# The first group's gate product moved from behind W_r to behind u, with its roundings and splits ahead of the convolution

### What is the reference?

```python
# hawk, H = 384
gate = xn @ Wg.T;  u = xn @ Wi.T
y  = causal_depthwise_conv4(u, conv_w) + conv_b
ig = sigmoid(y @ lru_Wi.T + lru_bi);  rg = sigmoid(y @ lru_Wg.T + lru_bg)
alpha = exp(-8 * softplus(lam) * rg)
xbeta = sqrt(1 - alpha**2 + 1e-6) * ig * y
h[t] = alpha[t] * h[t-1] + xbeta[t]
hawk = (gelu(gate) * h) @ Wo.T
# rwkv, x_prev is xn one token earlier
xr = mu_r * xn + (1 - mu_r) * x_prev;  xk = mu_k * xn + (1 - mu_k) * x_prev
rwkv = sigmoid(xr @ W_r.T) * (relu(xk @ W_k.T)**2 @ W_v.T)
```

### What was edited?

TensorE's order in group A becomes u, gate, k, r, input gate. The gate's product is put into psB, which is free at that point, and r's into psA, behind the reading of u. The waits that guard psA and psB follow. ScalarE rounds xt and Wg right after it has taken xt, ahead of u, and then prepares Exp, loads Gelu's table, takes the gate, rounds lru_Wi, squares k, takes r and rounds lru_Wg. VectorE splits xt and Wg between the mixing for k and the mixing for r, and the steps that begin the softplus come after the first part of the convolution's taps.

```diff
-        gate_psum = [psA, psA]
+        gate_psum = [psB, psA]
         k_psum = [psC, psB]
-        r_psum = [psB, psA]
+        r_psum = [psA, psA]
@@ project_gate
                     pe.wait_ge(xt_hi_ready, 1)
+                    pe.wait_ge(xt_taken, XT_A)
                 for c in range(KH):
-                    if g == A:
-                        pe.wait_ge(u_taken[c], 1)
-                    else:
+                    if g == B:
                         pe.wait_ge(rg_taken[c], 1)
@@ project_r
                     pe.wait_ge(w_loaded["W_r"], 16)
-                    pe.wait_ge(xt_taken, XT_A)
+                    pe.wait_ge(u_taken[0], 1)
+                    pe.wait_ge(u_taken[1], 1)
@@ input_gate
-                    pe.wait_ge(r_taken, 1)
+                    pe.wait_ge(gate_taken, 1)
@@ recurrence_gate
-                    pe.wait_ge(gate_taken, 1)
+                    pe.wait_ge(r_taken, 1)
+                    pe.wait_ge(u_taken[2], 1)
@@ TensorE
                 project_u_half(1, k)
+            project_gate(A)
             project_k(A)
             project_r(A)
-            project_gate(A)
             input_gate(A)
@@ ScalarE
                 take_xt_half(1, k)
+            round_xt_A()
+            round_weight("Wg")
+            act.wait_ge(p_loaded, 16)
+            for c in range(KH):
+                take_u(A, c)
             preload_table(ACT.Exp, 1)
             act.wait_ge(setup_dve, 1)
             nc.scalar.activation(sp[:, 1, :], sp[:, 0, :], ACT.Exp).then_inc(setup_act, 1)
-            act.wait_ge(p_loaded, 16)
-            for c in range(KH):
-                take_u(A, c)
-            round_xt_A()
-            round_weight("Wg")
+            preload_table(ACT.Gelu, 2)
+            gelu_gate(A)
+            round_weight("lru_Wi")
             square_k(A)
-            round_weight("lru_Wi")
             tanh_receptance(A)
             round_weight("lru_Wg")
-            preload_table(ACT.Gelu, 2)
-            gelu_gate(A)
             round_weight("Wi")
@@ VectorE
             mix_k(A)
+            split_xt(A)
+            split_weight("Wg")
             mix_r(A)
-            tap(A, 2, 0)
-            softplus_begin()
-            tap(A, 2, 1)
-            for n in (1, 0):
+            for n in (2, 1, 0):
                 tap(A, n, 0)
                 tap(A, n, 1)
             tap(A, 2, 2)
-            split_xt(A)
+            softplus_begin()
             tap(A, 1, 2)
-            split_weight("Wg")
             tap(A, 0, 2)
```

### What does the profiler show before the change?

How to read it: one execution, slowest core, us unless ns; L and a number is a source line. 1 busy time by engine, 2 the same in 40 slices (tenths; PEclk the granted TensorE clock), 3 DMA queues, 4 the chain that set the end, 5 groups by cost and what they waited for, 6 DMA issues and landing times.

```text
span 99.6 us, 897 instructions; the slowest of 8 cores (98.9 to 99.6 us)
## 1 busy us (share of the span) xinstructions
PE 94.3 (95%) x298; PEld 63.3 (64%) x298; DVE 63.1 (63%) x108; ACT 56.9 (57%) x76; POOL 16.7 (17%) x29
## 2 busy tenths in 40 slices
PE   3999899999999999999999999999999999999960
PEld 3998774436888888888548888888634443444310
DVE  0476399999997377943899999700029963912230
ACT  5130679987677487668899290898499730000000
POOL 3000003899987500000000000000000000000000
PEclk9999988888888888888888888888888888888887
DMA  2978999300000033000000000000000000022023
GB/s 62 231 174 300 358 298 359 118 0 3 7 0 0 0 72 138 3 0 0 0 0 0 7 0 0 0 0 0 0 0 0 0 0 0 0 105 81 25 105 105
DMA packets 3140, 6.36 MB, mean 64 GB/s; under 512 B 448, under 2 KB 704, under 8 KB 3136
## 3 DMA queue, kind: packets, MB, share of 16 engines
q1 hardware_dynamic: 3136, 6.31, 20.0%
HBM read 5.26 MB, written 1.05 MB: 63 GB/s over the span
## 4 chain that ended last, share of the span: by engine, by line
PE 77%; DVE 12%; DMA 6%; SPq 1%; ACT 1%; issue 0%; DVEq 0%
PE psA L287 31%; PE psB L287 27%; PE psB L459 6%; PE psC L459 6%; DMA z<-weights 6%; DVE y L715 5%; PE psC L287 4%; DVE xk L696 1%; DVE xr L696 1%; DVE xt_lo L680 1%; PE psC L328 1%; DVE w_lo L673 1%; SPq L259 1%; DVE xr L689 1%; ACT xt L506 1%; DVE acc L745 0%
## 5 line engine op out<-in xcount | busy, mean ns | idle before, releaser
L715 DVE SCALAR_TENSOR_TENSOR y<-u,par,y 128x512 f32<-128x512 f32 x18 | 12.6, 747 | 3.6 <-ACT y L526 3.6
L579 ACT ACT_TABLE_LOAD x9 | 11.5, 1283 | 0.9 <-PEq L924 0.7
L866 POOL TENSOR_SCALAR sp<-sp 128x3 f32<-128x3 f32 x6 | 9.3, 1558 | 0.5
L827 DVE TENSOR_TENSOR a<-a,y 128x512 f32<-128x512 f32 x3 | 1.9, 692 | 9.9 <-ACT a L574 9.9
L287 PE MATMUL psA<-y_hi,w_hi 128*128 128x512 f32 x18 | 7.9, 439 | 0.0
L287 PE MATMUL psA<-y_hi,w_lo 128*128 128x512 f32 x18 | 7.8, 433 | 0.0
L287 PE MATMUL psB<-ident 128*128 128x128 f32 x24 | 5.4, 413 | 1.5 <-POOL minus_half L878 1.5
L287 PE MATMUL psA<-xt,z 128*128 128x256 f32 x24 | 6.1, 408 | 0.4 <-ACT xt L506 0.3
L459 PE MATMUL psB<-z,w_full 128*128 128x512 f32 x12 | 6.5, 699 | 0.0
L459 PE MATMUL psC<-z,w_full 128*128 128x512 f32 x12 | 6.5, 699 | 0.0
L287 PEld LDWEIGHTS psB<-ident 128*128 128x128 f32 x24 | 5.1, 323 | 1.5 <-POOL minus_half L878 1.5
(11 more groups left out here) (112 smaller groups left out, 188.5 us busy)
## 6 DMA issues: line engine op xcount, KB each, us to landing
x_in<-x SPq DMA_DIRECT2D x4, 256.0 KB, 6.6
x_in<-x_t SPq DMA_DIRECT2D x2, 512.0 KB, 7.4
z<-weights SPq DMA_DIRECT2D x2, 384.0 KB, 6.5
w_full<-weights SPq DMA_DIRECT2D x3, 256.0 KB, 7.5
out_t<-acc SPq DMA_DIRECT2D x3, 256.0 KB, 2.2
a<-weights SPq DMA_DIRECT2D x1, 576.0 KB, 8.7
hb<-weights SPq DMA_DIRECT2D x1, 576.0 KB, 10.4
w_full<-weights SPq DMA_DIRECT2D x1, 384.0 KB, 10.6
```

Source lines behind the costliest of these rows:

```text
L579: nc.scalar.activation(table_probe[:, 1 + n:2 + n], table_probe[:, 0:1], function)
L715: V.scalar_tensor_tensor(out=y[:, c, :], in0=u[:, c, at:at + T], scalar=pcol("conv_w", c * TAPS + n), in1=y[:, c, :], op0=ALU.mult, op1=AL ...
L827: V.tensor_tensor(a2[B][:, c, :], a2[B][:, c, :], y[:, c, :], ALU.mult).then_inc(by_ready[c], 1)
L866: after(G.tensor_scalar(sp[:, 6, :], sp[:, 6, :], 1.0 / (2 * n + 1), None, ALU.add))
```

### What were the times without the change?

| what | value |
|---|---|
| time, median of 3 runs (lowest to highest) | 101.49 us (101.42 to 101.96) |
| the profiled execution: its own time, span of its slowest core | 101.4 us, 99.6 us |
| granted clock of the cores in it, over the whole span | 0.830 to 0.835 |
| granted clock, slowest core, up to 12 us / after 13 us | 1.00 / 0.81 |
| busy share of the span: PE, VectorE, ScalarE, GpSimd | 95%, 63%, 57%, 17% |
| waits of TensorE's matmuls in total | 1.5 us at the start, 0.3 us at 11 us |
| PE starts: k, r, gate, input gate of A, transposes of B, recurrence gate of A | 14.36, 18.56, 23.02, 27.87, 34.96, 35.91 us |
| ScalarE: last half of xt taken, first u taken | ends 11.48, starts 13.59 us |
| ScalarE: rounding of xt, of Wg, tanh of r | 1.09, 0.87, 1.03 us |
| VectorE, group B: statistics, variances, adding epsilon | 1.40, 0.38, 0.17 us |
| GpSimd: softplus steps, rstd of B | 16.50 to 32.74, 32.82 to 33.86 us |

### What was expected?

TensorE was taken to bound the kernel, its products running back to back after 14 us at a granted clock of 0.81. The sum was 101.5 + 1.05 (gate's later start) + 0.45 (transposes' wait) = 103.0 us, range 102.2 to 104.0.

### Did it help?

The kernel now needs 2.2% more time.

| | before | after |
|---|---|---|
| time, median of 4 runs each (lowest to highest) | 101.45 us (101.42 to 101.96) | 103.70 us (103.34 to 104.71) |
| profiled execution: its time, span of its slowest core | 101.4, 99.6 us | 103.34, 101.6 us |
| granted clock, mean over the span, by core | 0.830 to 0.835 | 0.831 to 0.835 |

The ratio is 1.0221, 95% interval 1.0123 to 1.0318: slower, by 2.25 us in the medians and 1.9 to 2.0 us in the two profiled executions. Whether it is slower by more than 2% the interval leaves open.

The account below looks back on a forecast made before the run.

Parts of the forecast that it names:

- The most that the change could win: TensorE's wait ahead of the gate's first product, the only one the change can remove: worth 0.26 us.
- The gate's start behind VectorE's splits of xt and Wg: TensorE after u: the gate waits for Wg's split, starts near 15.65 us; +1.05 us net, carried to the end.
- The second slip: TensorE's transposes for the second group wait for the last xn tiles, 0.2 to 1.0 us; taken as 0.45 us.
- A table load of 1.28 us on ScalarE for tanh behind Gelu: ScalarE's tanh after r: another table load of 1.28 us would push the wait ahead of the transposes further.
- The strongest way to the other side: TensorE's 1.3 us pause restores full clock for some 8 us, saving about 1.5 us: 101.3 us; faster given 0.06.

### Why was the prediction right in direction and time, and one term too small?

The kernel was forecast at 103.0 us, within 102.2 to 104.0; it took 103.7 us against 101.45, ratio 1.022 (1.012 to 1.032).

The main cause: from 11 us to the end TensorE has one pause of 0.26 us in the kernel before, and the change gave it two longer ones that nothing later absorbs. It waits 1.25 us for the split of Wg, because the gate now follows u and VectorE's mixing for k, split of xt and split of Wg end only at 15.49 us. And it stands 0.88 us longer ahead of the second group's transposes and loses 0.15 us within them, because r's product now ends at 28.97 us instead of 22.94, and behind it come, in order, ScalarE's tanh of r and rounding of lru_Wg, VectorE's split of it and statistics, and rstd, the second group's reciprocal standard deviation, which its normalised input xn needs; on TensorE only the input gate's product, and no longer the gate's as well, is left between r's product and the transposes to cover that. The traces of before and after, on one chip, count 1.10 us for the first, net, and 1.03 us for the second. With W_k put back ahead of the gate and lru_Wg rounded ahead of the tanh of r, the kernel is level with the one before (ratio 0.9988, 0.9959 to 1.0018), where the changed kernel had 1.0134 on the same chip, another than that of the result: there what these two edits give back is the whole loss. On the chip of the result they were counted, to 1.96 of the 2.0 us by which the span grew, and not taken away.

Point by point:

- The most that the change could win was put at 0.26 us, the delay of the gate's first product, though its weight load showed 1.08 us idle. The trace of the kernel before bears this out: its eight products of r, 0.525 us apart from 18.56 us on, end their row at 22.76, and the gate's first starts at 23.02. The kernel before with the splits made early, and TensorE's order kept, has a ratio of 0.9998 (0.9966 to 1.0029), so that nothing like 1 us was gained there; but its transposes wait 0.5 to 0.7 us for xn, and part of a gain may have gone into that wait.
- The gate's start behind VectorE's splits of xt and Wg was forecast at 15.65 us, a net loss of 1.05 us. It started at 15.55, in a trace 0.17 us ahead, and cost 1.10 us. This was read straight from durations on VectorE, which did not change with their new place.
- The second slip, TensorE's wait for xn ahead of the second group's transposes, was forecast by its right mechanism and mis-sized: 0.45 us was taken from a bracket of 0.2 to 1.0, below its middle and with no reason given, and it measured 1.03. The step that failed is the end of the row that leads to xn: split, statistics, rstd and a split of Wi were allowed to end anywhere from 35.5 to 36.3. rstd ended at 36.17, because VectorE's split of Wi ran beside it from 34.32 to 35.27 and stretched it from 1.04 to 1.68 us. With that split moved behind the normalisation rstd took 1.05 us and the kernel, on the other chip, 95.95 instead of 96.58 us. Without the 0.64 us of stretch the slip would have been some 0.4 us, by an estimate from these figures, which is what was forecast. In the kernel before the same split had ended ahead of rstd, so its row of 1.04 us was one without company.
- The Trainium skill, page "SBUF — State Buffer", section "SBUF: two separate sides", says that a VectorE operation with two SBUF inputs and a GpSimd operation that reads SBUF hold a shared pair of ports one at a time, for a whole instruction. The trace agrees in the main: rstd began 0.78 us before the split ended and took 0.64 us longer, a little less than the whole overlap.
- A table load of 1.28 us on ScalarE for tanh behind Gelu was named as a risk. It did not come: nine loads before, nine after.
- The strongest way to the other side was the full clock coming back after the pause, for a saving of about 1.5 us and a time of 101.3 us (the terms of the forecast give 103.0 - 1.5 = 101.5). On the chip of the result it did not: 0.81 in every stretch from 14 us on. On another chip, whose clock still stood at 1.00 when the pause came, it partly did: with a wait of 1.6 us ahead of the gate the clock stayed up until past 22 us instead of 16, and some 0.7 us came back by r's start. There the whole change cost 1.3%, and the time was level again (1.0007) with the second slip alone taken away, by rounding lru_Wg ahead of the tanh of r. The rest of that wait, 0.9 us, cost nothing either: with W_k put back too, TensorE came earlier but stood 0.4 us waiting for xn, and at the recurrence gate, which follows the transposes, that kernel was ahead of the one with the wait by 0.02 us only.
- The later softplus steps stand in the chain of waits of the changed kernel, ahead of rstd, and are not what made it late: they end 3.8 us before rstd starts, and with lru_Wg's rounding moved and those steps left where they are, xn came at 33.73 us on the other chip, against 36.20. Where the slip is gone they do set rstd again, as in the kernel before.

What stays open: how the loss divides between the two waits was counted from the two traces on the chip whose clock stays at 0.81, and no kernel with one of them taken away ran there. The experiments, all on the other chip, show the causes and that together they are all of it there, but their gains (0.8 us for W_k's place, 1.1 for lru_Wg's rounding, 1.3 for both) do not add up: the clock gives part of the first wait back, and xn, which the softplus steps then set, hides the rest. No trace of the kernel before was taken on that chip.

### What carries over to other kernels?

Before a product is moved ahead, add up what the engines ahead of it must still finish at its new place; here the product that was ready filled the time in which the other's operands were made. Then follow what stands behind the product that moved back: a rounding queued in order behind its reader held up the next group on two further engines. And read the duration of a small GpSimd operation together with what VectorE does beside it.

### What did the runs show of the hardware?

- rstd on GpSimd, 128x4 elements, took 1.04 or 1.05 us with VectorE idle beside it (five traces) and 1.68 us beside a VectorE subtraction of 0.95 us (two traces). A softplus step of 0.23 us took 1.00 us beside the same subtraction.
- The same kernel took 101.45 us in one set of runs and 95.37 in another, taken to be of two chips. On the first the granted clock fell to 0.81 at 12 us and stayed; in the traces of the second it fell and rose several times under a dense row of products. Where TensorE paused for 1.6 us at 14 us, the clock still at 1.00, it first fell at 22 to 28 us (two kernels), without the pause at 15 to 16 us (three kernels); the order of the gate and W_k differs between the two as well.
- At a granted clock of 1.00 the rounded 512-column products follow each other every 0.234 us, against 0.262 at 0.81, and the float32 ones every 0.43 us, against 0.525.
